# Graph attention on one core: the dense stages of the attention layers moved into the loop over node groups

## What was changed

The sums of a block of five groups stay in SBUF in one buffer `gst`, which is stored to HBM once per block instead of once per group. In the loop, one block behind, TensorE multiplies them with the weights: first the denominators, then, after VectorE's reciprocal, the heads. The bias is a row of the weights. VectorE normalises, averages the heads, and either writes the new table rows (first pass; they are stored to a second table per block) or adds to the residual (second pass). After a loop only the last block's stages remain. The edge-feature sums are accumulated in PSUM by three small matmuls per window in place of one wide one with additions on VectorE. The per-node product follows the second loop by itself, written out over 25 blocks with its copies on VectorE and ScalarE in turn. A `redo` pass under a condition repeats the dense stages if a window has more than 384 edges.

```diff
-        gst = new(AGG, NG, H, GN)
+        gst = new(AGG, H, BN)
 def win_vector(d, layer):                     # low_part
-                if w == WG - 1:
-                    sums = group_sums((b if n >= 0 else b - 1) * NG + g)
-                    for c in range(1, CH):
-                        last = v.scalar_tensor_tensor(sums, seg_chunks[:, c], own_chunk[:, c:c + 1], sums, ALU.mult, ALU.add)
-                        d.drain()
+            def dense(b, g):
+                if g == 1:
+                    d.wait_ge(s("gat_den"), b + (layer * B + 1))
+                    reciprocals(d)
+                    d.drain().then_inc(s("gat_rec"), 1)
+                if g == 2:
+                    d.wait_ge(s("gat_psum"), b + (layer * B + 1))
+                    normalise(d)
+                    d.drain().then_inc(s("gat_y"), 1)
+                    if layer == 1:
+                        heads_sum(d)
+                        add_heads(d, b)
+                        d.drain()
+                if g == 3 and layer == 0:
+                    d.wait_ge(s("gat_tanh"), b + 1)
+                    wait_some(d, s("gat_hT"), b)
+                    heads_sum(d)
+                    d.drain().then_inc(s("gat_h"), 1)
+                    d.wait_ge(s("table_stored"), b * 16 + 16)
+                    mean(d)
+                if g == 5 and layer == 0:
+                    d.wait_ge(s("gat_v"), b + 1)
+                    logit_parts(d, b)
+                    d.drain().then_inc(s("gat_xt"), 1)
...
                     if g in ER_PART:
                         d.wait_ge(er_loaded[g], b * 16 + 16 * (layer * B + 1))
+                    if not first(b):
+                        dense(b - 1, g)
                     d.wait_ge(rows_loaded[g], b * ROWS + ROWS * (layer * B + 1))
                     logits(d, rows_sl[:, g], er_sl[:, g], WG, b * NG + (ng + g + 1))
...
+        def reciprocals(d):
+            v.reciprocal(srec, gat_den)
+        def normalise(d):
+            v.tensor_tensor(yv, gat_sum.rearrange("p (k f) -> p k f", f=F), bc(srec, 2, F), ALU.mult)
 def seg_mms(out, ef_slot, w, oh):
-            return mm(out, lhsT=ef_sl[:, ef_slot, w, :], rhs=flat(oh), start=True, stop=True)
+            for c in range(CH):
+                last = mm(out, lhsT=ef_sl[:, ef_slot, w, c * EF:(c + 1) * EF], rhs=oh[:, c, :], start=(c == 0), stop=(c == CH - 1))
+            return last
 def win_tensor(pe, layer):
             def aggregate(b, g):
                 n = b * NG + (ng + g)
+                wait_some(pe, s("win_evac"), n)
+                for x in summed_with(layer, g):
+                    pe.wait_ge(adj_loaded[x], b * (16 * WG) + 16 * WG)
+                    for k in range(WG):
+                        last = seg_mms(seg_sum[:, k * WN:(k + 1) * WN], built_before(layer, x), k, coh[:, x, k * CH:(k + 1) * CH, :])
+                    last.then_inc(adj_used[x], 1)
                 pe.wait_ge(s("exp_made"), n + 1)
-                wait_some(pe, s("win_evac"), n)
                 for w in range(WG):
                     last = agg_mms(agg_sum[:, w * WH:(w + 1) * WH], g, w)
+            def dense(b, g):
+                n = b + layer * B
+                if g == 0:
+                    pe.wait_ge(s("win_evac"), b * NG + (ng + NG))
+                    if layer == 0:
+                        wait_some(pe, s("gat_xt"), b)
+                    den_mms().then_inc(s("gat_den"), 1)
+                if g == 1:
+                    pe.wait_ge(s("gat_rec"), n + 1)
+                    gat_mms().then_inc(s("gat_psum"), 1)
+                if g == 3 and layer == 0:
+                    pe.wait_ge(s("gat_h"), b + 1)
+                    transpose_mm().then_inc(s("gat_hT"), 1)
+                if g == 4 and layer == 0:
+                    pe.wait_ge(s("gat_hTc"), b + 1)
+                    logit_mm().then_inc(s("gat_v"), 1)
             for b in rounds(pe, B):
                 for g in range(NG):
                     todo = list(steps_of(layer, g))
                     for n in todo:
                         adjacency(b, n)
+                    if not first(b):
+                        dense(b - 1, g)
                     aggregate(b, g)
+            for g in range(NG):
+                dense(B - 1, g)
+        def head_slices():
+            for half in range(2):
+                for h in range(H):
+                    yield half * H + h, h, gst[:, h, half * NT:(half + 1) * NT]
+        def den_mms():
+            for k, h, part_ in head_slices():
+                last = mm(gat_den[:, k:k + 1], lhsT=part_, rhs=wgat[:, h, F:AGG], start=True, stop=True)
+            return last
+        def gat_mms():
+            for k, h, part_ in head_slices():
+                last = mm(gat_sum[:, k * F:(k + 1) * F], lhsT=part_, rhs=wgat[:, h, 0:F], start=True, stop=True)
+            return last
+        def per_node_tensor(pe):
+            pe.wait_ge(s("we_made"), 1)
+            for b in range(B):
+                if b >= 4:
+                    pe.wait_ge(s("pn_evac_act" if b % 2 else "pn_evac"), (b - 4) // 2 + 1)
                 for half in range(2):
+                    last = mm(pn_sum(b)[:, half, :], lhsT=seg_t[:, (2 * b + half) * NT:(2 * b + half + 1) * NT], rhs=we, start=True, stop=True)
+                last.then_inc(s("pn_psum"), 1)
 def win_scalar(act, layer):                   # finish
-                act.wait_ge(win_stored[g], b * 16 + 16 * B * layer)
                 act.wait_ge(s("win_psum"), group + (ng + 1))
-                act_(gst[:, g], agg_sum.rearrange("p (n h) -> p h n", h=H), ACT.Copy).then_inc(s("win_evac"), 1)
-                act.wait_ge(s("win_evac"), group + (ng + 1))
-                act.dma_start(agg_d[:, :, bass.ds(group * GN, GN)], gst[:, g]).then_inc(win_stored[g], 16)
+                if g == 0:
+                    wait_some(act, s("agg_stored"), b * 16 + 16 * B * layer)
+                    wait_some(act, s("gat_psum"), b + layer * B)
+                for x in summed_with(layer, g):
+                    act_(group_sums(b * NG + x), seg_sum, ACT.Copy)
+                act_(gst[:, :, g * GN:(g + 1) * GN], agg_sum.rearrange("p (n h) -> p h n", h=H), ACT.Identity, bias=tiny).then_inc(s("win_evac"), 1)
+                if g == NG - 1:
+                    act.wait_ge(s("win_evac"), group + (ng + 1))
+                    act.dma_start(agg_d[:, :, bass.ds(b * BN, BN)], gst).then_inc(s("agg_stored"), 16)
 block.sync
-            sp.wait_ge(s("gat_done"), 2)
```

More of the change, by code:

```diff
@@ L96, in build @@
         max_d = dram("max_d", [1, NW * WH])
-        table_d = dram("table_d", [N, XC])
+        table_d = [dram(f"table{i}_d", [N, XC]) for i in range(2)]
         er_d = dram("er_d", [N, H])
@@ L139, in build @@
         ews = new(P, 4)
-        own_chunk = new(EC3, CH)
         seg_off = top[0]
-        seg_t = new(EC3, N)
+        seg_t = new(EF, N)
         nover, cum, offv = (at(seg_off + i * 640, NT, NW) for i in range(3))
@@ L159, in build @@
         vw = new(F, 2, 2 * H)
-        gbias = new(NT, H * F)
+        vw_two = new(P, 4 * H)
+        tiny = new(AGG, 1)
         rec_sl = new(P, NG, WG, CH * REC)
@@ L180, in build @@
         grh = new(P, NG, WG * CH, WH)
-        gst = new(AGG, NG, H, GN)
+        gst = new(AGG, H, BN)
+        srec = new(NT, 2 * H)
+        yv = new(NT, 2 * H, F)
+        hm = new(NT, 2, F)
+        hT = new(2 * F, NT)
+        xt_two = new(NT, 2, XC)
         top_o = new(P, 3, WH)
@@ L259, in build @@
         wf = new(F, 4, F)
-        we = new(EC3, QC)
+        we = new(EF, QC)
         bconv = new(P, 12, F)
@@ L601, in pair, with pn_sum, summed_with @@
             return ((bank[0], bank[1]), (bank[2], bank[3]), (bank[5], bank[7]))[n % 3]
-        seg_sum = bank[4][0:EC3, 0:WG * CH * WN]
-        seg_chunks = seg_sum.rearrange("p (w c j) -> p c w j", c=CH, j=WN)
+        def pn_sum(b):
+            return bank[b % 4][0:NT, 0:2 * QC].rearrange("p (t q) -> p t q", q=QC)
         def group_sums(group):
-            return seg_t[:, bass.ds(group * GN, GN)].rearrange("p (w j) -> p w j", j=WN)
+            return seg_t[:, bass.ds(group * GN, GN)]
+        def summed_with(layer, g):
+            return [x for x in ADJ[layer] if step_group(layer, x, WG - 1) == g]
         agg_sum = bank[6][0:AGG, 0:WG * WH]
+        seg_sum = bank[6][0:EF, WG * WH:WG * WH + GN]
+        gat_den = bank[4][0:NT, 0:2 * H]
+        gat_sum = bank[4][0:NT, 0:2 * H * F]
+        gat_tr = bank[4][0:2 * F, 0:NT]
+        gat_v = bank[4][0:NT, 0:4 * H]
         def none_before(b, n):
@@ L687, in ga_base, with redo_sync @@
             return eng.value_load(n_items, min_val=0, max_val=NW) if layer else 0
[L689 to L697, removed]
+        def redo_sync(sp, layer):
+            count = sp.value_load(n_items, min_val=0, max_val=NW)
+            with sp.If(count > 0):
+                if layer == 0:
+                    sp.wait_ge(s("table_stored"), 16 + 16 * B)
+                sp.wait_ge(s("gat_psum"), B * (layer + 1))
+                if layer == 1:
```

(170 more changed lines are left out.)

161 lines of the change are left out of this document (55 added, 106 removed).

## The program it belongs to

```python
def _gat_conv(x, src, dst, W, al, ar, b, act):      # twice: act is tanh, then identity
    z = (x @ W).reshape(N, H, F)                     # H = 4 heads, F = 64
    el, er = sum(z * al), sum(z * ar)
    e = leaky_relu(el[src] + er[dst], 0.2)
    ex = exp(e - segment_max(e, dst)[dst])
    alpha = ex / segment_sum(ex, dst)[dst]
    return act(segment_sum(z[src] * alpha, dst) + b)
h = _gat_conv(x, W1, ..., tanh).mean(heads)
x = layernorm(x + _gat_conv(h, W2, ..., identity).mean(heads))
...
x = layernorm(x + _L1(x, edge_weight))               # three normalised graph convolutions
x = layernorm(x + segment_sum(x[src], dst))
# fourth layer, twice: relu(segment_sum(h[src] + edge_attr @ We + be, dst) + h) + bias, batch norm
```

## The kernel as it stood

| what | value |
|---|---|
| median of 3 runs | 7822.92 us (7796.27 to 7835.97) |
| the profiled execution's own time | 7859.65 us |
| its span in the profile | 7857.8 us |
| TensorE matmul, busy | 4439.1 us (56%) |
| VectorE, busy | 3861.2 us (49%) |
| ScalarE, busy | 2183.7 us (28%) |
| GpSimd, busy | 3289.1 us (42%) |
| mean HBM traffic over the span | 177 GB/s |
| chain that ended last | another core or an unknown queue 18%; DVE 18%; issue 15%; DMA 13%; PE 12%; ACT 10% |

### Its profile

One profiled execution on the slowest core, in us unless ns is written; L12 is line 12 of the kernel. 1 busy time (PEld: TensorE's weight loads), 2 busy tenths in 40 slices (PEclk: granted clock), 3 DMA queues, 4 the chain that ended last, 5 costly groups with the idle time before them and its releaser, 6 DMA issues.

```text
span 7857.8 us, 115069 instructions
## 1 busy us (share of the span) xinstructions
PE 4439.1 (56%) x28861; PEld 2908.4 (37%) x28861; DVE 3861.2 (49%) x12512; ACT 2183.7 (28%) x6191; POOL 3289.1 (42%) x3352
## 2 busy tenths in 40 slices
PE   1455554555555466344434544444467888888875
PEld 1232222233222234122222222222236776676665
DVE  4565665656666564354545555554565111123444
ACT  0344443444444441133323333333330000000000
POOL 4565666656566522656555665555620000000000
PEclk9666766666667677566666666666677999999998
DMA  5444444444545442344444444444444989899987
GB/s 95 112 137 132 136 138 132 135 128 127 140 131 146 123 127 58 97 119 106 118 108 118 120 104 118 112 118 117 109 117 177 416 342 415 346 415 399 370 329 293
DMA packets 913220, 1391.11 MB, mean 177 GB/s; under 512 B 481527, under 2 KB 661905, under 8 KB 896598
## 3 DMA queue, kind: packets, MB, share of 16 engines
q1 hardware_dynamic: 576475, 878.02, 32.2%
q0 software_dynamic: 128976, 222.12, 12.5%
q10 hardware_dynamic: 207462, 287.87, 10.6%
HBM read 1014.17 MB, written 373.27 MB: 177 GB/s over the span
## 4 chain that ended last, share of the span: by engine, by line
another core or an unknown queue 18%; DVE 18%; issue 15%; DMA 13%; PE 12%; ACT 10%; ACTq 6%; DVEq 4%; SPq 3%
DMA arena<-adj_w_d 8%; ACT arena L1956 6%; DMA arena<-adj_c_d 4%; PE bank L1821 3%; ACTq L2005 2%; PE bank L1822 2%; PE bank L1825 2%; DVE arena L1164 2%; DVE arena L1033 2%; DVE arena L1034 1%; ACT arena L1984 1%; DVE arena L1079 1%; DVE arena L1059 1%; PE bank L1671 1%
## 5 line engine op out<-in xcount | busy, mean ns | idle before, releaser
L819 POOL DMA_INDIRECT arena<-table_d,arena x3136 | 3157.3, 1007 | 2428.1 <-issue 1211.7
L1671 PE MATMUL bank<-arena 128*128 128x500 f16 x3750 | 1318.1, 489 | 1385.3 <-issue 776.3
L1692 PE MATMUL bank<-arena 128*65 128x40 f32 x7500 | 696.4, 252 | 1185.0 <-issue 946.9
L1671 PEld LDWEIGHTS bank<-arena 128*128 128x128 f16 x3750 | 426.0, 121 | 2064.4 <-issue 1741.6
L1956 ACT ACTIVATE arena<-arena 128x128 f16<-128x128 f16 x3750 | 1121.4, 396 | 66.8 <-issue 35.9
L1692 PEld LDWEIGHTS bank<-arena 128*65 128x65 f32 x7500 | 645.7, 167 | 1322.0 <-issue 1186.7
L1821 PE MATMUL bank<-arena 125*128 125x250 f16 x3750 | 855.7, 274 | 179.9 <-DMA arena<-adj_w_d 135.4
L1822 PE MATMUL bank<-arena 125*128 125x250 f16 x3750 | 851.7, 273 | 0.0
L1033 DVE TENSOR_SCALAR arena<-arena 128x500 f16<-128x500 f16 x1875 | 683.9, 365 | 236.4 <-remote 156.4
L1673 PE MATMUL bank<-arena 128*128 128x500 f16 x1875 | 675.5, 465 | 192.6 <-issue 189.5
L1115 DVE SCALAR_TENSOR_TENSOR arena<-arena,bank 128x250 f16<-128x250 f16 x1250 | 457.3, 408 | 526.3 <-ACT arena L1984 296.4
(11 more groups left out here) (260 smaller groups left out, 4161.0 us busy)
## 6 DMA issues: line engine op xcount, KB each, us to landing
arena<-adj_w_d SPq DMA_DIRECT2D x720, 625.0 KB, 10.9
arena<-adj_c_d SPq DMA_DIRECT2D x345, 625.0 KB, 11.3
adj_w_d<-arena ACTq DMA_DIRECT2D x125, 1250.0 KB
arena<-msg_d SPq DMA_DIRECT2D x1250, 103.5 KB
msg_d<-arena POOLq DMA_DIRECT2D x196, 552.0 KB
adj_c_d<-arena ACTq DMA_DIRECT2D x125, 625.0 KB
arena<-table_d,arena POOLq DMA_INDIRECT x3136
arena<-in_edge_features ACTq DMA_DIRECT2D x625, 51.0 KB
```

Of the source, the lines that this page charges most:

```text
L819: g_.indirect_dma_start(ring[:, i, k * XC:(k + 1) * XC], None, table_d, bass.IndirectOffsetOnAxis(ap=row_idx[:, j * BK + k:j * BK + k + 1] ...
L1671: mm(wb, lhsT=row_oh[:, slot, c, i, :], rhs=col_oh[:, slot, c, :], start=(c == 0 and i == 0), stop=(c == CH - 1 and i == 1))
L1692: last = mm(out, lhsT=rows_sl[:, g, w, c, 0:AGG], rhs=grh[:, g, w * CH + c, :], start=(c == 0), stop=(c == CH - 1))
```

## Expected

The prediction took the dense stages between the loops, and the loops themselves with no engine full, to bound the kernel. 7823 - 232 saved + 60 for waits = 7651; predicted 7650 us, range 7535 to 7825.

## Measured

The kernel now needs 0.85% more time.

The changed kernel takes 7895.34 us (median of 10 runs, 7888.54 to 7921.96) against 7836.45 us before (10 runs): a ratio of 1.0085, 95% interval [1.0064, 1.0106]. It is 59 us slower. The profiled execution took 7856.42 us, 39 us under its median, the profiled one of before 7859.65 us, 23 us over its own; the two traces therefore hide about 60 us of the difference.

A forecast was written before the change was run, and what follows sets the result against it.

The forecast's parts named there:

- The saving between the loops: Dense stages between the loops: 122 us saved before the second pass's first gather, 110 before the degrees, together 232 us.
- The step that failed: In the loops: the number of TensorE's products doesn't seem to set the pace; no cost was entered for added products.
- No engine is full: In the loops: one of two places taken to bound the kernel, with no engine full there.
- The argument for that step: Second loop, a third fewer adjacency windows, takes 2766 us; the first at most 2931 with all of the preparation.
- The allowance of 60 us for new waits: In the loops: 1.2 us per block for new waits, 60 us in 50 blocks.
- The way to a slower time that was named: In the loops: TensorE's idle time grows a fifth with its products, 515 us more, time 8106 us; slower had chance 0.14.

## Afterwards

### Why the prediction was wrong

**The saving between the loops was right.** Forecast were 232 us: 122 before the second pass's gathers and 110 before the degrees. The traces show 133.6 and 109.7, 243 us. The 12 us above the forecast are the gather, which starts 7.0 us after the table's store is issued, where 19.2 had been taken over from before; the last block's stages took 12.0 us, estimated 11. Making the dense stages run one block behind does take them off the path.

**The step that failed is that the number of TensorE's products would not set the loops' pace.** The prediction put that cost at nothing; it is the main cause of the slower time, the largest that was measured (146 us, the new waits next with 131). The change puts 4200 more small matmul instructions on TensorE: 2500 because one wide product for the feature sums became three narrow ones, 1700 moved in with the dense stages. With 2500 of them taken out again the kernel took 7749.77 us, 146 less than the changed one; with 2500 like them put into the kernel before, without any wait, it took 1.0135 times its time, 106 us more (78 to 134 by its interval). That is 58 and 42 ns for each instruction. If the 1700 moved ones cost as much, which was not measured, the 4200 come to 178 to 245 us of the 302 us by which the loops grew. Fed without a gap, 30 such products take 1.17 us at a granted clock of 1.00, the 2.4 GHz level, and 1.97 us at 0.50, the 1.2 GHz level, as two rows of the changed kernel's first loop show:

```profile
434.73 1.97 PE L1715 MATMUL bank<-arena 128*34 128x10 f32 x30
...
3113.44 1.17 PE L1715 MATMUL bank<-arena 128*34 128x10 f32 x30 [2.02 <-ACT arena L2069]
```

These are 66 and 39 ns for each. So each cost about its whole time on the engine, although TensorE was busy for only 1473 of the 2852 us of the first loop before. "No engine is full" did not mean that work on one of them is free. The Trainium skill, "TensorE: Matmul & The Clock Gate", section "Wait — 56ns, not 53.3ns?", says that matmuls never start less than about 25 ns apart, however few their columns; the 39 ns here, for 10 columns, don't contradict it.

**The argument for that step compared two loops that differ in more than their windows.** It was said that the second loop, 2766 us long, has a third fewer adjacency windows and is hardly shorter than the first, so that the count doesn't matter. The first took 2852 us, 86 more. And the second loop waits for other things: VectorE stands 567 us before adding the penalties to the logits, for ScalarE, a wait that is not among the longer ones of the first:

```profile
DVE arena L1059 <- ACT arena L1961: 567.3, 55, 21.7
```

TensorE also gets less done there, at a lower granted clock (0.62 against 0.70). In the trace before, cut into stretches of 10 us, those of the second loop (3300 to 5700 us) in which GpSimd was busy with gathers for 7 us or more hold 18.2 matmuls on average, those with under 2 us hold 40.1; in the first loop (250 to 2900 us) it is 26.1 and 32.0. That goes together in time; what causes it is not shown. One size varied alone, as the added products do, answers the question; two loops side by side did not.

**The allowance of 60 us for new waits was too small.** The forecast had 1.2 us for each of the 50 blocks. Moving the two places at which VectorE waits for TensorE, with the same work, gave 131 us back (7764.00 us, ratio 0.9918 to the kernel before), although most of that waiting stayed or moved to other places; and one such wait per block put into the first loop of the kernel before cost 107 us, 4.3 us for each of its 25 blocks. VectorE feeds ScalarE and paces GpSimd's gathers, so a wait in it is passed on. In the first loop GpSimd stood 49 us for the step that VectorE counts behind its one-hot matrices in the kernel before, 254 us in the changed one, and 145 us in the kernel before with the one wait more, in this order:

```profile
POOL arena L819 <- DVEq L1147: 48.8, 23, 3.8
POOL arena L832 <- DVEq L1185: 253.8, 29, 19.6
POOL arena L819 <- DVEq L1147: 145.3, 30, 15.8
```

**What is left is open.** With the waits moved and two thirds of the feature-sum products left out, the kernel took 219 us less than the changed one, of 302 to be explained; alone the two edits gave 131 and 146. About a fifth overlaps, and that only within the interval (173 to 264 us back). Of the other 83 us, the 1700 instructions still there would be 71 to 99 at 42 to 58 ns each, but no run took them away. A lower clock is a rival for the same 83 us that no run sets apart. Stretches of the first and the second loop, before and then after (busy us and count for PE, PEld, DVE, ACT, POOL, then granted clock, DMA share, GB/s):

```profile
79.20:2931.10 2851.90, 1472.60 (x7875) 794.50 (x7875) 1687.29 (x5572) 1194.29 (x3451) 1650.24 (x1666) 0.70 0.48 129
3083.80:5849.60 2765.80, 1209.13 (x6500) 661.43 (x6500) 1401.78 (x4475) 855.14 (x2425) 1623.56 (x1666) 0.62 0.43 112
...
79.10:3132.40 3053.30, 1721.35 (x10239) 979.19 (x10239) 1685.75 (x5588) 1216.18 (x3497) 1630.47 (x1666) 0.66 0.45 121
3151.40:5954.10 2802.70, 1367.48 (x8268) 806.46 (x8268) 1416.07 (x4490) 859.50 (x2422) 1609.70 (x1666) 0.63 0.42 111
```

and of the sums per node and head alone (busy us and count for PE, PEld), first loop, before and after:

```profile
79.20:2931.10 2851.90, 341.97 (x3750) 315.93 (x3750) 0.70 0.48 129
79.10:3132.40 3053.30, 442.11 (x3750) 388.50 (x3750) 0.66 0.45 121
```

The same 3750 instructions kept TensorE busy 100 us longer, with the first loop's granted clock down from 0.70 to 0.66. In every variant of the changed kernel that clock was 0.66 or 0.67, also in the one that took 219 us less, and in the kernel before with products or a wait added 0.69. So the clock explains little of the 146, 131, 106 and 107 us; how much of the rest it is, and why it is lower, is not shown.

**The way to a slower time that was named had the right source and the wrong mechanism.** It let TensorE's idle time grow in proportion to its products, by 515 us, and the time to 8106. By the four stretches above TensorE's busy time in the loops grew by 407 us, and its idle time fell by 169. The instructions cost about their own time on the engine, and the kernel ended at 7895 us.

### What to carry to other kernels

Before moving a stage into a loop where "no engine is full", put the same number of instructions into the old loop as dead work and time it: here that one run would have shown that about 100 us per 2500 small matmul instructions go to the path. Be careful with several narrow products in place of one wide one: count them at their whole time on the engine, until a run shows that it has slack where it counts. (What sparing VectorE its additions gave back here was not measured.) When a loop carries a stage one block behind, look for each wait at what the other engine must have done by then in its own program order, and put the product ahead of work that it doesn't need: the order of one small product against two windows was worth 1.1%. And when such a wait is moved, look where it turns up again before calling it gone.

### What the hardware showed that was not expected

TensorE slows in stretches for no dependence that the profile shows, more often while GpSimd gathers. Stretches of 10 us in the second loop after (busy us and count for PE, PEld, DVE, ACT, POOL, then granted clock, DMA share, GB/s):

```profile
3400.00:3410.00 10.00, 6.33 (x36) 4.08 (x37) 8.65 (x25) 6.14 (x18) 7.79 (x9) 0.58 0.49 127
3410.00:3420.00 10.00, 2.88 (x5) 0.41 (x4) 6.19 (x23) 0.70 (x1) 7.68 (x8) 0.50 0.25 45
3420.00:3430.00 10.00, 2.30 (x4) 0.42 (x4) 1.87 (x4) 0.00 (x0) 7.75 (x9) 0.50 0.37 103
3430.00:3440.00 10.00, 6.27 (x59) 5.07 (x60) 3.80 (x9) 5.20 (x17) 1.35 (x2) 0.50 0.16 34
```

and TensorE's timeline in the third of them:

```profile
3421.70 0.57 PE L1721 MATMUL bank<-arena 128*128 128x500 f16 x1 [2.22 <-issue]
3424.51 0.58 PE L1721 MATMUL bank<-arena 128*128 128x500 f16 x1 [2.24 <-issue]
3427.30 0.57 PE L1721 MATMUL bank<-arena 128*128 128x500 f16 x1 [2.21 <-issue]
```

Matmuls of one window, before which the profile shows nothing that they wait for, start 2.8 us apart; with GpSimd nearly idle 59 are done in the next 10 us, at the same granted clock of 0.50, which is the 1.2 GHz level. What holds them is open, and no run here took the gathers away. The Trainium skill, "Runtime: NRT & Kernel Launch", section "Instruction fetch mechanics", says that each engine streams its instructions through a DMA queue of its own, that this is mostly hidden, and that a taken branch can break it; no run here shows whether that is what happens. The volume on the instruction queues doesn't follow the time: the larger of them moved 1.93 MB before and 2.83 MB after, but also 2.83 MB in the run with one third of the sums, which is faster than the kernel before, and 1.93 MB in the run with the added products, which is slower than the changed kernel.
